# An order of its own for the last four graphs, and transposes that accumulate onto P in PSUM

**Trace summary.** How to read it: one execution, slowest core, us unless ns; L and a number is a source line. 1 busy time by engine, 2 the same in 40 slices (tenths; PEclk the granted TensorE clock), 3 DMA queues, 4 the chain that set the end, 5 groups by cost and what they waited for, 6 DMA issues and landing times.

```text
span 1264.9 us, 21637 instructions
## 1 busy us (share of the span) xinstructions
PE 1242.5 (98%) x6422; PEld 1054.0 (83%) x6422; DVE 1110.0 (88%) x3244; ACT 642.3 (51%) x1318; POOL 719.9 (57%) x1547
## 2 busy tenths in 40 slices
PE   9999999999999999999999999999999999999994
PEld 8888888888888888888888888888888888888872
DVE  5588999998999998989998899998899999899985
ACT  5445455555555555554555554555554555545542
POOL 3155555665556665656665656566555666555653
PEclk9999999999999999999999999999999999999996
DMA  8102222212222211222221222221222221221101
GB/s 304 39 14 94 94 92 101 92 48 79 92 97 96 92 63 64 92 101 92 92 76 51 92 101 92 97 86 39 90 100 92 100 93 39 87 92 59 67 35 41
DMA packets 42787, 106.57 MB, mean 84 GB/s; under 512 B 3504, under 2 KB 3632, under 8 KB 38576
## 3 DMA queue, kind: packets, MB, share of 16 engines
q1 hardware_dynamic: 42672, 105.20, 23.9%
HBM read 71.63 MB, written 33.55 MB: 83 GB/s over the span
## 4 chain that ended last, share of the span: by engine, by line
PE 97%; DVE 1%; issue 0%; POOL 0%; ACT 0%; POOLq 0%; DVEq 0%
PE hu_ps L310 34%; PE v_ps L320 28%; PE s_ps L359 14%; PE l_ps L375 7%; PE kv_ps L348 7%; PE s_ps L390 1%; PE s_ps L395 1%; PE s_ps L388 1%; PE s_ps L386 1%; PE s_ps L299 1%; PE kv_ps L299 1%; PE l_ps L299 0%; DVE x L513 0%; PE setup_ps L310 0%; DVE res L646 0%
## 5 line engine op out<-in xcount | busy, mean ns | idle before, releaser
L310 PE MATMUL hu_ps<-ht,u_w 128*128 128x512 f32 x1902 | 474.5, 391 | 0.0
L310 PEld LDWEIGHTS hu_ps<-ht,u_w 128*128 128x128 f32 x1902 | 349.2, 188 | 66.1
L320 PE MATMUL v_ps<-vo_w,ht 128*128 128x512 f32 x1536 | 384.2, 399 | 0.0
L320 PEld LDWEIGHTS v_ps<-vo_w,ht 128*128 128x128 f32 x1536 | 279.0, 188 | 54.4
L359 PEld LDWEIGHTS s_ps<-hu,ht 128*128 128x128 f32 x1536 | 201.1, 191 | 10.0
L359 PE MATMUL s_ps<-hu,ht 128*128 128x256 f32 x1536 | 204.2, 282 | 0.0
L672 POOL TENSOR_TENSOR ht<-xt,ht 128x512 fp32r<-128x512 f32 x128 | 184.7, 1455 | 5.4 <-ACT ht L428 5.4
L712 POOL TENSOR_SCALAR var_eps<-moments 128x2 f32<-128x2 f32 (+1 forms) x129 | 30.0, 232 | 258.6 <-DVE moments L606 258.6
L513 DVE TENSOR_TENSOR hu<-hu_ps,hu 128x512 fp32r<-128x512 f32 x254 | 169.5, 668 | 3.7 <-ACT hu L454 3.4
L468 ACT ACTIVATE p_sb<-s_ps 128x256 f32<-128x256 f32 x128 | 49.3, 385 | 213.6 <-PE s_ps L359 213.6
L491 ACT ACTIVATE hu<-hu_ps 128x512 fp32r<-128x512 f32 x124 | 74.2, 599 | 129.0 <-PE hu_ps L310 125.4
(11 more groups left out here) (115 smaller groups left out, 1953.0 us busy)
## 6 DMA issues: line engine op xcount, KB each, us to landing
xt<-xt_dram SPq DMA_DIRECT2D x32, 1024.0 KB, 5.3
xn<-x_dram SPq DMA_DIRECT2D x32, 1024.0 KB, 5.3
out_dram<-y SPq DMA_DIRECT2D x128, 256.0 KB, 2.0
xt<-w_lang_dram SPq DMA_DIRECT2D x4, 256.0 KB, 3.5
xt<-w_grav_dram SPq DMA_DIRECT2D x1, 1024.0 KB, 7.4
xn<-w_v_dram SPq DMA_DIRECT2D x1, 1024.0 KB, 9.6
xn<-w_ot_dram SPq DMA_DIRECT2D x1, 1024.0 KB, 11.7
bias<-bias_dram SPq DMA_DIRECT2D x1, 256.0 KB, 9.8
```

The costliest lines, as they stand in the source:

```text
L310: mm = pe.matmul(ps[:, :], u_w[:, a, kind, row_at[d] + c - d, :], ht[:, b, (m // C) % 2, d, :, :], start=(d == 0 and (a, b) == PASSES[0]), ...
L320: mm = pe.matmul(v_ps[:, :], ht[:, a, (m // GROUP) % 2, c, m % GROUP, :], vo_w[:, b, c, :], start=(c == 0 and (a, b) == PASSES[0]), stop=( ...
```

**Old kernel.**

| what | us |
|---|---|
| median of 3 runs | 1267.57 (1267.17 to 1267.88) |
| profiled execution, its own time / its span | 1266.8 / 1264.9 |
| PE / DVE / POOL / ACT busy in the span | 1242.5 / 1110.0 / 719.9 / 642.3 |
| PE busy from 1215 us to the end | 29.0 |
| DVE busy from 1215 us to the end | 35.7 |
| POOL busy from 1215 us to the end | 20.6 |
| ACT busy from 1215 us to the end | 17.2 |
| idle of PE in the 50 us from 1215 us | 21.0 |

**Task.**

```python
z_l, z_g, v = h @ W_lang.T, h @ W_grav.T, h @ W_V.T
A_l = relu(zn @ zn.T) * not_eye                    # zn = z_l / |z_l|
A_g = exp(-d2 / (2 * sigma**2)) * not_eye          # d2 from z_g @ z_g.T and its diagonal
K = w_l * row_norm(A_l) + (1 - w_l) * row_norm(A_g)
out = (K @ v) @ W_O.T
x = layernorm(x + out)
W = support * kernel                               # both are adj
x = layernorm(x + (einsum('bnf,nm->bmf', x, W) + bias))
```

**Modification.** The slots before 124 keep their order. In every slot the two transposes of P are accumulated onto P in its PSUM bank (`start=False`), so two additions of VectorE per graph are gone, and the exponential reads PSUM. For the last four graphs (END = 124) each engine has a list of its own. Two of them have their scores in the banks of hu, which are free by then; P, its lowered copy and v get further homes in idle tiles. From graph 122 on the low part of x1 is made by GpSimd, but for the last graph, the product `kmix` of the last four is made by ScalarE, and the two deviations of a graph are separate GpSimd instructions.

```diff
+        END = B - GROUP
+        def s_bank(g):
+            return {END + 1: hu_ps[0], END + 2: hu_ps[1]}.get(g, s_ps[g % 2])
+        def p_tile(g):
+            return end_p[g % 2] if g >= END + 2 else p_sb[:, g % 2, :]
+        def down_tile(g):
+            return end_down if g > END and g % 2 else p_down
+        def v_bank(g):
+            return setup_ps if g > END and g % 2 else v_ps
...
+            def turn_onto(out, tile):
+                return pe.matmul(out, tile, ident[:, :], start=False, stop=True, is_transpose=True,
+                                 skip_group_check=True)
-                    pe.transpose(s[:, 0:P], p_sb[:, m % 2, 0:P], ident[:, :])
+                turn_onto(s[:, 0:P], p_tile(g)[:, 0:P])
-                    pe.transpose(s[:, P:2 * P], p_down[:, :], ident[:, :])
+                turn_onto(s[:, P:2 * P], down_tile(g)[:, :])
...
+            mix_values(END - 2)
+            score_at_end(END)
+            score_at_end(END + 1)
+            aggregate(END - 3)
+            turn_k(END - 1)
+            turn_scores(END)
+            score_at_end(END + 2)
+            turn_scores(END + 1)
+            mix_values(END - 1)
+            score_at_end(END + 3)
+            values_at_end(END + 1)
...
+            values_at_end(END + 3)
+            turn_k(END + 2)
+            aggregate(END)
+            mix_values(END + 2)
+            turn_k(END + 3)
+            mix_values(END + 3)
+            aggregate(END + 1)
+            aggregate(END + 2)
+            aggregate(END + 3)
...
 # ScalarE
+            def distance_exp(g):
+                if g >= END:
+                    act.wait_ge(edges_g, g)
+                act.wait_ge(edges_l, g + 1)
+                act.wait_ge(bias_set, g + 1)
+                act.activation(gauss[:, :], s_bank(g)[:, P:2 * P], ACT.Exp, scale=inv_s2,
+                               bias=exp_bias[:, g % 2:g % 2 + 1]).then_inc(gauss_exp, 1)
+            def k_mix(g):
+                act.wait_ge(coef_set, g + 1)
+                act.wait_ge(k_set, g)
+                act.activation(kmix[:, :], edges[:, g % 2, 0, :], ACT.Copy, scale=coef[:, g % 2, 0:1]).then_inc(mix_l, 1)
...
 # VectorE
-                    dve.tensor_tensor(scores[:, :], s[:, 0:P], p_sb[:, m % 2, 0:P], ALU.add).then_inc(scores_set, 1)
-                    dve.tensor_tensor(near[:, :], s[:, P:2 * P], p_sb[:, m % 2, P:2 * P], ALU.add).then_inc(gauss_arg, 1)
+                dve.scalar_tensor_tensor(edges[:, g % 2, 0, :], s_bank(g)[:, 0:P], 0.0, edges[:, g % 2, 1, :],
+                                         ALU.max, ALU.mult, accum_out=degree[:, g % 2, 0:1]).then_inc(edges_l, 1)
...
+            k_full(END + 3)
+            mean_1(END + 2)
+            add_bias(END)
+            kt_low(END + 3)
+            mean_2(END)
+            normal_1(END + 2)
+            add_x(END + 3)
+            spread_1(END + 3)
+            mean_1(END + 3)
+            add_bias(END + 1)
+            mean_2(END + 1)
+            normal_1(END + 3)
+            add_bias(END + 2)
+            x1_low(END + 3)
+            mean_2(END + 2)
+            add_bias(END + 3)
+            mean_2(END + 3)
...
 # GpSimd
+            norms(END)
+            norms(END + 1)
+            deviation_1(END - 2)
+            floors(END)
+            coefs(END)
+            x1_low(END - 2)
+            deviation_1(END - 1)
+            floors(END + 1)
+            coefs(END + 1)
+            norms(END + 2)
+            norms(END + 3)
+            deviation_2(END - 3)
+            x1_low(END - 1)
+            deviation_1(END)
+            floors(END + 2)
+            coefs(END + 2)
+            x1_low(END)
+            deviation_2(END - 2)
+            deviation_1(END + 1)
+            floors(END + 3)
+            coefs(END + 3)
+            x1_low(END + 1)
...
```

More of the change, by code:

```diff
@@ L223, in build, with v_tile @@
         PASSES = ((0, 0), (0, 1), (1, 0))
[L225 to L234, removed]
+        END = B - GROUP
+        spare_f32 = xt[:, 0].rearrange("p c n -> p (c n)")
+        end_p = [spare_f32[:, k * 2 * P:(k + 1) * 2 * P] for k in range(2)]
+        end_down = spare_f32[:, 4 * P:5 * P]
+        def s_bank(g):
[6 more added lines that the diff above has]
+            return setup_ps if g > END and g % 2 else v_ps
+        def v_tile(part, g):
+            if g >= END + 2:
+                return hu[:, part, 0, g % 2].rearrange("p b l n -> p (b l n)")[:, 0:D]
+            return v[:, part, g % 2, :]
         block = ctx.enter_context(nc.Block())
@@ L401, in _, with mix_values @@
-            run(pe, slot)
+            def turn_onto(out, tile):
+                return pe.matmul(out, tile, ident[:, :], start=False, stop=True, is_transpose=True,
+                                 skip_group_check=True)
+            def mix_values(g):
+                pe.wait_ge(v_lo, g + 1)
+                pe.wait_ge(kt_lo, g + 1)
+                if g >= 1:
+                    pe.wait_ge(res1_set, g)
+                for a, b in PASSES:
+                    mm = pe.matmul(kv_ps[:, :], kt[:, a, g % 2, :], v_tile(b, g),
+                                   start=(a, b) == PASSES[0], stop=(a, b) == PASSES[-1])
+                mm.then_inc(kv_mm, 1)
@@ new lines, in score @@
+            def score(g):
+                if g % GROUP == 0:
+                    pe.wait_ge(hu_lo[0], g + GROUP)
+                for c in range(C):
+                    if g % GROUP == 0 and c == C - 1:
+                        pe.wait_ge(hu_lo[1], g + GROUP)
+                    for a, b in PASSES:
+                        mm = pe.matmul(s_bank(g)[:, 0:2 * P], ht[:, a, (g // GROUP) % 2, c, g % GROUP, :],
+                                       hu[:, b, (g // GROUP) % 2, c, g % GROUP, :, :],
+                                       start=(c == 0 and (a, b) == PASSES[0]),
+                                       stop=(c == C - 1 and (a, b) == PASSES[-1]))
+                mm.then_inc(p_mm, 1)
@@ new lines, in project_ahead, with aggregate @@
+            def project_ahead(m, k):
+                pe.wait_ge(ht_lo, unit(m + C, k)[2])
+                pe.wait_ge(hu_lo[k], m + 4)
+                project(m + C, k, hu_ps[k])
+            def aggregate(g):
+                pe.wait_ge(x1_lo, g + 1)
+                if g >= 1:
+                    pe.wait_ge(res2_set, g)
+                for a, b in PASSES:
+                    mm = pe.matmul(l1_ps[:, :], w1[:, a, :], x1[:, b, g % 2, :],
+                                   start=(a, b) == PASSES[0], stop=(a, b) == PASSES[-1])
+                mm.then_inc(l1_mm, 1)
@@ new lines, in turn_scores, with turn_k @@
+            def turn_scores(g):
+                s = s_bank(g)
+                pe.wait_ge(p_out, g + 1)
+                turn_onto(s[:, 0:P], p_tile(g)[:, 0:P])
+                pe.wait_ge(p_down_set, g + 1)
+                turn_onto(s[:, P:2 * P], down_tile(g)[:, :])
+                pe.wait_ge(norm_set, g + 1)
+                pe.transpose(s[:, 2 * P:3 * P], inv_norm[:, g % 2:g % 2 + 1].broadcast_to([P, P]),
+                             ident[:, :]).then_inc(turned, 1)
+            def turn_k(g):
+                pe.wait_ge(k_set, g + 1)
+                pe.transpose(s_bank(g)[:, 0:P], kmat[:, :], ident[:, :]).then_inc(kt_mm, 1)
@@ new lines, in _, with values_at_end @@
+            for m in range(END):
+                if m >= 2:
+                    mix_values(m - 2)
+                score(m)
+                project_ahead(m, 0)
+                if m >= 3:
+                    aggregate(m - 3)
+                project_ahead(m, 1)
+                turn_scores(m)
+                if m >= 1:
+                    turn_k(m - 1)
+                pe.wait_ge(v_lo, m + 1)
+                values(m + 1).then_inc(v_mm, 1)
+            def values_at_end(g):
+                if g > END + 1:
+                    pe.wait_ge(v_lo, g - 1)
+                values(g).then_inc(v_mm, 1)
@@ new lines, in score_at_end @@
+            def score_at_end(g):
+                if g in (END + 1, END + 2):
+                    pe.wait_ge(hu_lo[g - END - 1], B)
+                elif g == END + 3:
+                    pe.wait_ge(kt_lo, END)
+                score(g)
+            mix_values(END - 2)
[7 more added lines that the diff above has]
+            mix_values(END - 1)
@@ new lines, in split_next, with p_copy, v_high @@
+            def split_next(m, c):
+                q = ht_early(m, c)
+                if q is not None:
+                    if c == 0:
+                        group = q // C
+                        act.wait_ge(xt_in[group % 2], 16 * (group // 2 + 1))
+                    split_ht(q)
+            def p_copy(g):
+                act.wait_ge(p_mm, g + 1)
+                act.activation(p_tile(g)[:, 0:2 * P], s_bank(g)[:, 0:2 * P], ACT.Copy).then_inc(p_out, 1)
+            def v_high(g):
+                if g in (END, END + 1):
+                    act.wait_ge(kv_mm, g - 1)
+                act.wait_ge(v_mm, g + 1)
```

(249 more changed lines are left out.)

330 lines of the change are left out of this document (106 added, 224 removed).

**Effect.** The edit saved 0.66% of the run time.

The changed kernel takes 1259.18 us (median of 4 runs, 1258.62 to 1259.53) against 1267.69 us before: ratio 0.9934, 95% interval 0.9921 to 0.9946, or 8.5 us. The profiled execution took 1259.53 us, its span is 1257.8 us.

A forecast was written before the change was run, and what follows sets the result against it. The prediction took TensorE to bound the slots up to 123, and VectorE and each graph's chain through all engines to bound the tail. Gains of 5.7 and 1.8 us summed to 7.5 us, or 1260 us, range 1256 to 1264.5 us.

The forecast's parts named there:

- The slots up to 123 do not change: Slots up to 123: TensorE is busy without a gap, so two additions fewer per graph on VectorE gain nothing.
- The tail has some 16 us to give: VectorE from slot 124 on: some 9.5 us of idling and 6.8 us of removed work, ideal gain about 16 us.
- the second term: Tail: eight additions, four kmix and five low parts of x1 removed from VectorE, together 6.8 us of the ideal gain.
- GpSimd's list sets the last kmat, near 1238.5 us: Tail: with 33 us of in-order GpSimd work, the last kmat starts near 1238.5 instead of 1244.2 us, gaining 5.7 us.
- Behind the last kmat 1.8 us are gained: From last kmat to end: 20.7 us, about 18 needed by the last graph's chain at the lower clock; 1.8 us gained.
- The sum: Whole tail: 5.7 us up to the last kmat plus 1.8 us behind it give 7.5 us, or 1260 us.
- The other outcome that I named: Tail: GpSimd's in-order list delays coefficients and x1, lower clock comes early; about 1270 us; chance of slower 0.04.

**Why the prediction was right in its time and only partly in its reasons.**

**The slots up to 123 do not change: right.** TensorE has no gap there, and the slots are 9.42 us long in both kernels. With the accumulating transposes alone, in the old order, the kernel took 1267.02 us against 1267.56 us, a ratio of 0.9996 with an interval that contains 1. Here and below the kernel before was taken anew beside each experiment.

**The tail has some 16 us to give, 9.5 us of VectorE's idling and 6.8 us of its work: the step that failed is the second term.** It took the relief (two additions per graph, kmix and five low parts of x1 taken from VectorE) as a gain of its own. In the old order it was none. With the additions alone gone the time stayed as it was (1267.02 us), and with kmix on ScalarE and the low parts of x1 at the end of GpSimd's slots besides, the kernel took 1272.34 us against 1267.09, 5.3 us slower; another place for them in the old order was not tried. With the new order and homes but no relief it took 1262.71 us against 1267.56, 4.9 us faster. The main cause of the measured 8.5 us is thus the order of the last four graphs, with the homes that it needs: alone it makes 4.9 us, and the relief under it 3.5 us more. How the order does it is read from the traces: the four scores start within 6.5 us, where they started 7.36 us apart each, and the last graph comes out of its transposes 16.2 us behind the first score of graph 124 instead of 27.4. What the homes, the separate deviations and each engine's list contribute singly was not separated. From VectorE's first instruction of graph 124 to its last pass 37.1 us now (1215.70 to 1252.81) instead of 45.2, and by the prediction's own count some 5 us of idling are left of 9.5, so about half of that term came.

**GpSimd's list sets the last kmat, near 1238.5 us: half right.** I reckoned 33 us of GpSimd work from 1215 us on, with five subtractions at 1.46 us, and a gain of 5.7 us up to the last kmat (the K of the last graph). The subtractions took 1.27 to 1.42 us. Measured were 30.4 us (the sum of the 5 us windows), and the kmat started at 1240.45 us, 4.8 us sooner than before once both are counted from the first score of graph 124. GpSimd was indeed close to full (4.50, 4.64 and 4.56 of 5 us from 1225 to 1240 us). The chain to the last kmat ran through it: its last coefficients were done at 1239.91 us and kmix, which ScalarE makes from them, at 1240.34 us, 0.11 us ahead of the kmat.

```profile
1239.94 0.40 ACT L570 ACTIVATE kmix<-edges,coef 128x128 f32<-128x128 f32 x1
```

But it was not the one limit: VectorE had only 0.04 us of idle time from 1239.13 us to that kmat, and with the five subtractions of x1 back on VectorE, and 5.4 us less on GpSimd, the kernel took 1259.19 us, the same. VectorE was to have 28.9 us of work left; the windows show 32.1 us. Two instructions that were stretched by 0.87 and 0.48 us (last section) are part of the excess. So is the tail that starts 1.0 us later in this profile, with work of slot 123 that fell ahead of 1215 us before.

**Behind the last kmat 1.8 us are gained: under-sized.** 20.7 us became 17.35, 3.3 us. The 18 us that I gave the chain of the last graph were not worked out from rows. The terms, `x1f` being the result of the first layernorm: from kmat to the first statistics of the last graph 5.37 us before (1244.24 to 1249.61) and 4.03 after (1240.45 to 1244.48); from there to its `x1f` 4.77 before (1249.61 to 1254.38) and 2.85 after (1244.48 to 1247.33). From that `x1f` to the end it is 10.5 us in both. In the first term the product K @ v took 0.52 us less, as these rows of before and after show, in a window with a granted clock of 0.80 instead of 0.50, and the low part of x1 of graph 126 (0.60 us) no longer stands on VectorE between the last graph's addition of x and its statistics.

```profile
1246.75 1.62 PE L348 MATMUL kv_ps<-v,kt 128*128 128x512 f32 x3 [1.63 <-issue]
```

```profile
1242.40 1.10 PE L363 MATMUL kv_ps<-hu,kt 128*128 128x512 f32 x3 [0.74 <-issue]
```

The second term was a matter of order. Before, VectorE's aggregation of the last graph stood behind the bias addition of graph 126, which waited for TensorE, and GpSimd took both deviations in one instruction, hence waited for both moments:

```profile
1249.61 0.69 DVE L653 BATCH_NORM_STATS2 stats<-res 128x6 f32<-128x512 f32 x1
1249.75 1.65 PE L375 MATMUL l_ps<-x,w 128*128 128x512 f32 x3 [1.38 <-DVE x L513]
1251.44 0.69 DVE L591 TENSOR_TENSOR res<-l_ps,bias 128x512 f32<-128x512 f32 x1 [1.14 <-PE l_ps L375]
1252.04 0.17 DVE L596 BATCH_NORM_AGGREGATE moments<-stats 128x2 f32<-128x6 f32 x1
...
1253.33 0.22 POOL L712 TENSOR_SCALAR var_eps<-moments 128x2 f32<-128x2 f32 x1 [4.94 <-DVE moments L606]
```

These are rows of the timelines of the kernel before. In the changed one the aggregation follows its statistics at once, and the deviation waits only for GpSimd's own subtraction of graph 126:

```profile
1244.48 0.69 DVE L772 BATCH_NORM_STATS2 stats<-res 128x6 f32<-128x512 f32 x1
...
1245.07 1.27 POOL L975 TENSOR_TENSOR x<-x1f,x 128x512 fp32r<-128x512 f32 x1
1245.28 0.18 DVE L716 BATCH_NORM_AGGREGATE moments<-stats 128x2 f32<-128x6 f32 x1
...
1246.42 0.22 POOL L958 TENSOR_SCALAR var_eps<-moments 128x1 f32<-128x1 f32 x1
...
1247.33 0.55 DVE L748 TENSOR_SCALAR x1f<-res,moments,rstd 128x512 f32<-128x512 f32 x1 [0.25 <-POOL rstd L960]
```

**The sum.** 5.7 and 1.8 us were forecast, 4.8 and 3.3 came: 7.5 against 8.1 us of tail, and 1260 against 1259.18 us. The two errors went opposite ways, so that the sum came closer than its terms is luck. The other outcome that I named, a GpSimd list that delays x1 and some 1270 us, did not happen in the changed kernel; it happened in the old order, where the same subtractions on GpSimd, with kmix on ScalarE, made the kernel 5.3 us slower.

**What to carry to other kernels.**

In the drain of a software pipeline the order of the steady state need not be the right one. Here it paid to take the head of each remaining graph's longest chain (scores, norms, transposes) ahead of bulk work that nothing waits for yet (the values), and to use buffers that have fallen idle for it: 4.9 us of a tail of 52.4 us. Moving work off the busiest engine can help only where the receiving engine still delivers in time, so look first at who waits for that piece next. In this kernel the five subtractions on GpSimd were worth nothing in the new order, and in the old order, together with kmix on ScalarE, the kernel became 5.3 us slower. Put pieces back one at a time and also all together: singly the three cost 0.8, 0.85 and 0 us here, which would be 1.65 us, and together 3.5 us.

**What the runs showed of the hardware.**

A VectorE instruction with two SBUF inputs was held while GpSimd ran a 128x512 subtraction on SBUF. The diagonal reduction of 128x128, 0.29 us otherwise, took 1.16 us in the changed kernel and ended 0.14 us behind GpSimd's instruction, as these rows of VectorE's and GpSimd's timelines show:

```profile
1221.97 1.16 DVE L689 CUSTOM_DVE_ANT_0 scores<-xt,ident 128x128 f32<-128x128 f32 x1
```

```profile
1221.69 1.30 POOL L975 TENSOR_TENSOR x<-x1f,x 128x512 fp32r<-128x512 f32 x1
```

The last kmat, which reads `edges` and `kmix` from SBUF, was stretched likewise, from 0.35 to 0.83 us (1240.45 to 1241.28 us), beside this subtraction:

```profile
1239.87 1.27 POOL L975 TENSOR_TENSOR x<-x1f,x 128x512 fp32r<-128x512 f32 x1
```

It was stretched to 1.28 us in the kernel with the relief in the old order, where the reduction took 1.17, 0.98 and 0.96 us. Two instructions with one SBUF input were not held: the addition of the bias to PSUM at 1245.38 us and the statistics at 1246.11 us kept their 0.69 us beside GpSimd's subtraction of 1245.07 us. The Trainium skill, "SBUF — State Buffer", section "Who interferes with whom", states that a VectorE instruction with two SBUF inputs contends with a GpSimd instruction that reads SBUF, and that the pair of ports they share is an exclusive lock, for which the order of issue decides who blocks. The rows agree. With kmix back on VectorE, a `tensor_scalar` from SBUF to SBUF took 0.76 instead of 0.29 us at the same place, and this one has a single tensor input:

```profile
1240.44 0.76 DVE L692 TENSOR_SCALAR kmix<-edges,coef 128x128 f32<-128x128 f32 x1
```

The same section lists `tensor_scalar` among the operations that can take the shared pair.

The accumulating transposes cost TensorE what the plain ones did, starts 0.11 us apart (1200.21, 1200.32 and 1200.42 us after; 1199.22, 1199.33 and 1199.43 us before), and with them alone the kernel took 1267.02 us against 1267.56: the adding of P costs nothing that shows.

TensorE's granted clock has two levels, 1.2 and 2.4 GHz, 0.50 and 1.00 in the windows; a figure between them is a mean of stretches at both. It was 0.72 in one window of the kernel with order and homes alone (1230 to 1235 us), behind a window in which it was busy 2.74 of 5 us, and stood at 1.00 again from 1235 to 1240 us. In the changed kernel it kept 1.00 behind a window with 2.99 us, but in the kernel before it was 0.60 behind one with 2.98 us, so the busy time of a window of 5 us does not tell what comes next:

```profile
1235.00:1240.00 5.00, 2.98 (x17) 1.94 (x16) 4.90 (x16) 2.26 (x5) 2.40 (x7) 1.00 0.14 52
1240.00:1245.00 5.00, 3.09 (x7) 1.50 (x7) 4.30 (x15) 1.75 (x3) 3.40 (x8) 0.60 0.00 0
```

The values that ran at the lower clock took 4.04 us instead of 3.00.
